# Other places for the small operations of a row block's end among the splits of sweep 2

## The edit

The eight tables of lags get four more columns and other numbers. The part "moments" loses the operation that makes the value for the root, which gets a place of its own ("value"); "root" becomes "recip" and "square", and "rstd" becomes "fix", "rstd" and "shift". The functions `invert` and `newton` are kept for the places that do not belong to a row block's end of sweep 2. In `low`, VectorE no longer waits for the load of the raw slot, only for ScalarE's high part, which itself waits for that load.

```diff
--- before.py
+++ after.py
@@ -54,20 +54,21 @@
 
 
 
-STEP_NAMES = ("aggregate", "out", "relu", "add", "stats", "moments", "sqrt", "root", "rstd", "norm")
+STEP_NAMES = ("aggregate", "out", "relu", "add", "stats", "moments", "value", "sqrt", "recip", "square", "fix", "rstd",
+              "shift", "norm")
 LAGS = [
-    (4, 4, 8, 10, 11, 12, 14, 15, 16, 18),
-    (4, 4, 8, 10, 11, 12, 14, 15, 16, 18),
-    (4, 4, 8, 10, 11, 12, 14, 15, 16, 18),
-    (4, 4, 8, 10, 11, 12, 14, 15, 16, 18),
-    (4, 4, 8, 10, 11, 12, 14, 15, 16, 18),
-    (4, 4, 7, 8, 9, 10, 11, 12, 12, 13),
-    (4, 4, 6, 7, 7, 8, 8, 8, 8, 9),
-    (1, 1, 3, 5, 6, 7, 8, 9, 10, 11),
+    (3, 2, 8, 9, 10, 11, 11, 13, 14, 14, 15, 17, 18, 20),
+    (4, 3, 9, 10, 11, 12, 13, 15, 15, 16, 18, 18, 19, 21),
+    (4, 3, 9, 10, 11, 12, 13, 15, 16, 17, 20, 20, 20, 24),
+    (4, 4, 8, 10, 11, 12, 15, 17, 18, 19, 20, 22, 22, 24),
+    (4, 4, 8, 12, 13, 14, 15, 16, 16, 17, 18, 18, 19, 21),
+    (4, 4, 8, 12, 13, 13, 18, 18, 19, 19, 19, 19, 19, 21),
+    (4, 4, 9, 11, 13, 14, 14, 15, 16, 16, 17, 17, 20, 20),
+    (1, 1, 6, 8, 12, 13, 13, 14, 15, 18, 18, 18, 21, 22),
 ]
 STEP_AT = [{name: LAST[p] + lag for name, lag in zip(STEP_NAMES, LAGS[p])} for p in range(NB)]
 STEPS2 = max(at["norm"] for at in STEP_AT) + 1
-assert all(STEP_AT[p]["rstd"] <= STEP_AT[p + 2]["add"] for p in range(NB - 2))
+assert all(STEP_AT[p]["shift"] <= STEP_AT[p + 2]["add"] for p in range(NB - 2))
 assert all(STEP_AT[p]["norm"] <= STEP_AT[p + 1]["norm"] for p in range(NB - 1))
 
 
@@ -478,7 +479,7 @@
 
             def low(n, to):
                 hi, lo, c = to
-                dve.wait_ge(s_raw[n % RAW_SLOTS], loads(n))
+
                 dve.wait_ge(s_hi, split_count(n))
                 nc.vector.tensor_tensor(lo[:, c], slot(n), hi[:, c].bitcast(F32),
                                         ALU.subtract).then_inc(s_lo, 1)
@@ -507,21 +508,31 @@
             sroot = [root[q][:, JT:2 * JT] for q in range(2)]
             fix = [root[q][:, 2 * JT:3 * JT] for q in range(2)]
 
-            def invert(r, call, q=0):
-                base = call * ROOT_STEPS + 1
+            def reciprocal(r, call, q=0):
                 dve.wait_ge(s_sqrt[q], call + 1)
                 nc.vector.reciprocal(r, sroot[q]).then_inc(s_root[q], 1)
-                dve.wait_ge(s_root[q], base + 1)
+
+            def square(r, call, q=0):
+                dve.wait_ge(s_root[q], call * ROOT_STEPS + 2)
                 nc.vector.tensor_tensor(fix[q], r, r, ALU.mult).then_inc(s_root[q], 1)
 
-            def newton(r, done, call, q=0):
-                base = call * ROOT_STEPS + 1
-                dve.wait_ge(s_root[q], base + 2)
+            def times_value(call, q=0):
+                dve.wait_ge(s_root[q], call * ROOT_STEPS + 3)
                 nc.vector.scalar_tensor_tensor(out=fix[q], in0=fix[q], scalar=-0.5, in1=value[q],
                                                op0=ALU.mult, op1=ALU.mult).then_inc(s_root[q], 1)
-                dve.wait_ge(s_root[q], base + 3)
+
+            def correct(r, done, call, q=0):
+                dve.wait_ge(s_root[q], call * ROOT_STEPS + 4)
                 nc.vector.scalar_tensor_tensor(out=r, in0=fix[q], scalar=1.5, in1=r,
                                                op0=ALU.add, op1=ALU.mult).then_inc(done, 1)
+
+            def invert(r, call):
+                reciprocal(r, call)
+                square(r, call)
+
+            def newton(r, done, call):
+                times_value(call)
+                correct(r, done, call)
 
             def split_weights():
                 dve.wait_ge(s_w_hi, 1)
@@ -564,6 +575,8 @@
                 for t in range(JT):
                     ins = nc.vector.bn_aggr(meanvar[q][:, 2 * t:2 * t + 2], stats[q][:, 6 * t:6 * t + 6])
                 ins.then_inc(s, 1)
+
+            def variance(s, base, q=0):
                 dve.wait_ge(s, base + 3)
                 nc.vector.tensor_scalar(value[q], meanvar[q][:, 1:2 * JT:2], LN_EPS, None, ALU.add)\
                   .then_inc(s_root[q], 1)
@@ -653,6 +666,7 @@
                         statistics(rows(g - 1), s_ln, (g - 1) * LN_STEPS)
                     if v == TURN_DVE["moments"]:
                         moments(s_ln, (g - 1) * LN_STEPS)
+                        variance(s_ln, (g - 1) * LN_STEPS)
                     if v == TURN_DVE["root"]:
                         invert(rstd[0][:, :], (g - 1) * 2 + 1)
                         newton(rstd[0][:, :], s_ln, (g - 1) * 2 + 1)
@@ -693,6 +707,7 @@
                     statistics(rows(h), s_ln, h * LN_STEPS)
                 if m == LAST_DVE["moments"]:
                     moments(s_ln, h * LN_STEPS)
+                    variance(s_ln, h * LN_STEPS)
                 if m == LAST_DVE["invert"]:
                     invert(rstd[0][:, :], h * 2 + 1)
                 if m == LAST_DVE["newton"]:
@@ -718,12 +733,20 @@
                         statistics(rows(i), s_ln2[q], base, q)
                     if at["moments"] == m:
                         moments(s_ln2[q], base, q)
-                    if at["root"] == m:
+                    if at["value"] == m:
+                        variance(s_ln2[q], base, q)
+                    call, _ = end_root(p)
+                    if at["recip"] == m:
                         if p >= 2:
                             dve.wait_ge(s_fin, p - 1)
-                        invert(rstd[q][:, :], *end_root(p))
+                        reciprocal(rstd[q][:, :], call, q)
+                    if at["square"] == m:
+                        square(rstd[q][:, :], call, q)
+                    if at["fix"] == m:
+                        times_value(call, q)
                     if at["rstd"] == m:
-                        newton(rstd[q][:, :], s_ln2[q], *end_root(p))
+                        correct(rstd[q][:, :], s_ln2[q], call, q)
+                    if at["shift"] == m:
                         dve.wait_ge(s_ln2[q], base + 4)
                         nc.vector.scalar_tensor_tensor(out=shift[q][:, :], in0=meanvar[q][:, 0:2 * JT:2], scalar=-1.0,
                                                        in1=rstd[q][:, :], op0=ALU.mult, op1=ALU.mult)\
```

## The program it belongs to

```python
def _cxin_conv(x, a, eps, W, b):          # D = 128, three layers
    ax = a @ x                            # a is 4096 x 4096, x is 4096 x 128
    h = ax + (1.0 + eps[0]) * ax
    for i in range(3):
        h = relu(h @ W[i].T + b[i])
    return h

out1 = _cxin_conv(x,  adj, eps1, W1, b1)
out2 = _cxin_conv(x2, adj, eps2, W2, b2)
x = layernorm(x + concatenate((out1, out2), axis=1) @ Wm.T + bm)

d = sum(adj, axis=1) ** (-0.5)
x = layernorm(x + relu((d[:, None] * adj * d[None, :]) @ x @ W))
```

## Baseline

| what | value |
|---|---|
| median of 3 runs | 617.24 us (616.35 to 617.56) |
| profiled execution: its own time | 617.92 us |
| profiled execution: span in the trace | 616.1 us |
| TensorE matmuls busy | 594.9 us (97%) |
| VectorE busy | 500.8 us (81%) |
| ScalarE busy | 299.8 us (49%) |
| bytes read from HBM | 109.71 MB |
| mean granted TensorE clock | 0.995 of full |

### Its profile

One profiled execution on the slowest core, in us unless ns is written; L12 is line 12 of the kernel. 1 busy time (PEld: TensorE's weight loads), 2 busy tenths in 40 slices (PEclk: granted clock), 3 DMA queues, 4 the chain that ended last, 5 costly groups with the idle time before them and its releaser, 6 DMA issues.

```text
span 616.1 us, 7584 instructions
## 1 busy us (share of the span) xinstructions
PE 594.9 (97%) x2704; PEld 487.5 (79%) x2704; DVE 500.8 (81%) x791; ACT 299.8 (49%) x409; POOL 4.7 (1%) x13
## 2 busy tenths in 40 slices
PE   8999999999999999999999999999999999999982
PEld 5787787888888888888888888888888877888761
DVE  5999999989798868786868586757667986779994
ACT  5644733643454255225522442225644557558874
POOL 0000000000000000000000000000000000000001
PEclk9999999999999999999999999999999999999997
DMA  8965764653455335433533253344475587789931
GB/s 315 336 222 196 223 219 136 194 168 118 137 187 166 125 109 193 142 106 113 189 108 123 92 194 103 103 137 136 143 245 197 200 289 230 266 264 339 323 134 68
DMA packets 32853, 112.30 MB, mean 182 GB/s; under 512 B 3952, under 2 KB 4592, under 8 KB 32816
## 3 DMA queue, kind: packets, MB, share of 16 engines
q1 hardware_dynamic: 31968, 109.73, 52.9%
q0 software_dynamic: 560, 1.84, 0.8%
q10 hardware_dynamic: 288, 0.26, 0.1%
HBM read 109.71 MB, written 2.10 MB: 181 GB/s over the span
## 4 chain that ended last, share of the span: by engine, by line
PE 72%; DVE 16%; issue 5%; DMA 3%; ACT 3%; SPq 1%; DVEq 0%; ACTq 0%
PE sum L738 16%; PE sum L739 16%; PE sum L740 16%; PE ah L738 5%; PE ah L739 5%; PE ah L740 5%; DVE a_lo L483 5%; DVE rowacc L500 3%; DVE x_lo L483 2%; DMA raw<-adj 2%; PE mix L772 2%; PE mlp L754 1%; PE mlp L753 1%; PE mlp L756 1%; DMA part<-x 1%
## 5 line engine op out<-in xcount | busy, mean ns | idle before, releaser
L343 ACT ACTIVATE a_hi<-raw 128x1024 fp32r<-128x1024 f32 x161 | 169.3, 1060 | 214.5 <-PE ah L740 149.5
L483 DVE TENSOR_TENSOR a_lo<-raw,a_hi 128x1024 fp32r<-128x1024 f32 x161 | 195.5, 1221 | 69.1 <-ACT a_hi L343 68.2
L738 PE MATMUL sum<-a_hi,x_hi 128*128 128x512 f32 x512 | 201.3, 393 | 3.2 <-DVE a_lo L483 3.2
L740 PE MATMUL sum<-a_hi,x_lo 128*128 128x512 f32 x512 | 199.4, 389 | 0.0
L739 PE MATMUL sum<-a_lo,x_hi 128*128 128x512 f32 x512 | 199.3, 389 | 0.0
L500 DVE TENSOR_TENSOR rowacc<-rowacc,raw 128x1024 f32<-128x1024 f32 x120 | 146.3, 1219 | 0.1
L738 PEld LDWEIGHTS sum<-a_hi,x_hi 128*128 128x128 f32 x512 | 96.2, 188 | 24.9 <-issue 3.6
L740 PEld LDWEIGHTS sum<-a_hi,x_lo 128*128 128x128 f32 x512 | 96.1, 188 | 20.3
L739 PEld LDWEIGHTS sum<-a_lo,x_hi 128*128 128x128 f32 x512 | 96.2, 188 | 19.6 <-issue 0.2
L738 PE MATMUL ah<-a_hi,hs_hi 128*128 128x512 f32 x132 | 51.6, 391 | 0.1
L483 DVE TENSOR_TENSOR x_lo<-raw,x_hi 128x1024 fp32r<-128x1024 f32 x38 | 45.4, 1219 | 7.7 <-ACT x_hi L343 7.7
(11 more groups left out here) (85 smaller groups left out, 512.1 us busy)
## 6 DMA issues: line engine op xcount, KB each, us to landing
raw<-adj SPq DMA_DIRECT2D x199, 512.0 KB, 3.4
res<-x SPq DMA_DIRECT2D x7, 256.0 KB, 5.4
part<-x SPq DMA_DIRECT2D x7, 256.0 KB, 6.1
out<-res POOLq DMA_DIRECT2D x7, 256.0 KB, 2.3
wts<-weights SPq DMA_DIRECT2D x1, 576.0 KB, 5.4
raw<-adj SPq DMA_DIRECT2D x2, 256.0 KB, 3.6
out<-res SPq DMA_DIRECT2D x1, 256.0 KB, 2.0
res<-x ACTq DMA_DIRECT2D x1, 128.0 KB, 3.4
```

Source lines behind the costliest of these rows:

```text
L343: nc.scalar.activation(hi[:, c], slot(n), ACT.Copy).then_inc(s_hi, 1)
L483: nc.vector.tensor_tensor(lo[:, c], slot(n), hi[:, c].bitcast(F32), ALU.subtract).then_inc(s_lo, 1)
L738: nc.tensor.matmul(acc[:, :], w_hi[:, wc], hi[:, ac], start=first, stop=False)
L740: return nc.tensor.matmul(acc[:, :], w_lo[:, wc], hi[:, ac], start=False, stop=last)
```

## Expected

The prediction took VectorE to be the narrow engine in the last 40 us, holding up TensorE; 3.7 + 0.8 - 1.8 = 2.7 us gained gave 614.5 us, range 612.8 to 617.2 us.

## Timing with the edit

The edit saved 0.8% of the run time.

| what | before | after |
|---|---|---|
| median | 617.4 us (616.35 to 617.75, 4 runs) | 612.3 us (611.91 to 612.7, 4 runs) |
| profiled execution, its own time | 617.92 us | 612.05 us |
| span | 616.1 us | 610.3 us |
| VectorE busy | 500.8 us | 498.8 us |

The ratio is 0.992, with a 95% interval of 0.9903 to 0.9938: the changed kernel is 5.1 us faster by the medians. The two profiled executions stand 5.9 us apart in their own times and 5.8 us in their spans.

What follows compares the result with a forecast made beforehand.

Steps and rivals of the forecast that it cites:

- VectorE is the narrow engine at the end, and work leaves the stretch: In the last 40 us VectorE is narrow; 4.6 us of its work move out of the stretch in which TensorE needs it.
- The stops of TensorE are 4.2 us: TensorE waits seven times for a split, 2.1 us after a_lo and 2.1 us after x_lo; it ends 3.7 us earlier.
- Half a microsecond of waiting stays at the first stop, since little has moved by then: At the first of TensorE's seven stops for splits, 0.5 us of waiting was estimated to stay.
- The last aggregate starts 0.8 us sooner behind the last matmul: The last aggregate, which before starts 0.9 us after the last matmul, should find VectorE idle: 0.8 us gained.
- The tail, from the last aggregate to the last normalisation, loses 1.8 us: Moved work stands before the last relu, add and square root; last normalisation about 8.0 us after the aggregate, not 6.2: 1.8 us lost.
- The dropped wait of the splits removes nothing: VectorE's dropped wait for the load in the splits gains nothing, since ScalarE's part waits for the same load.
- The sum: Whole kernel: 3.7 us from the stops plus 0.8 us at the last aggregate less 1.8 us of tail, 2.7 us gained.
- The danger that I named: Small operations among earlier splits wait for ScalarE and stall VectorE: 1 us won, tail loses 2.5 us, 618.7 us; no own chance.

## Review

### Why the prediction was right in its direction and too small

The main cause first: the changed table lets VectorE reach the last splits of sweep 2 earlier (a split is the subtraction that makes a unit's low part, which TensorE needs before it can start the unit), so TensorE no longer stands still for them. From the point where both kernels are level (the first row block's aggregate, 537.0 us in both traces) TensorE needed 66.84 us to its last matmul before and 60.32 us after. With the new places for the last three row blocks alone it needed 63.85 us (614.57 us in all), with the last five 62.12 us (613.52 us), with all eight 60.32 us (612.3 us). So 2.99 us of the gain on TensorE come with the new places of the last three blocks, which put the adds and statistics of the two blocks before the last behind the last split. The other 3.53 us come with those of the first five blocks, in which much of the small work is done some splits later than it was and the first block's out product two steps earlier.

**VectorE is the narrow engine at the end, and work leaves the stretch.** Right. I reckoned with 4.6 us of work moved behind the last split; VectorE's busy time between the first block's aggregate and the last split fell by 4.33 us (60.09 to 55.76 us), and behind that split it rose by 3.86 us (6.86 to 10.72 us). What I had no term for is VectorE's idle time on the way there, which fell by 3.70 us (4.17 to 0.47 us).

**The stops of TensorE are 4.2 us.** Here the prediction failed: this term was mis-sized. I summed seven stops, in which TensorE waits for a split, from their idle time in the rows and, with 0.5 us left over, had TensorE end 3.7 us earlier; it gained 6.52 us when all of them went. An idle time in these rows counts from the end of a matmul of 0.39 us, but matmuls that are not held start every 0.227 us, each in the middle of the one before. A stop of the kernel before shows it:

```profile
580.78 0.39 PE L739 MATMUL sum<-x_lo,hs_hi 128*128 128x512 f32 x1
581.00 0.40 PE L740 MATMUL sum<-x_hi,hs_lo 128*128 128x512 f32 x1
582.01 0.47 PE L738 MATMUL sum<-x_hi,hs_hi 128*128 128x512 f32 x1 [0.61 <-DVE x_lo L483]
582.32 0.39 PE L739 MATMUL sum<-x_lo,hs_hi 128*128 128x512 f32 x1
```

The row says 0.61 us. From start to start it is 1.01 us where 0.23 us would do: 0.78 us lost. The matmul behind the restart comes after 0.31 us, so 0.08 us more. The seven stops (0.78, 0.69, 0.62, 0.67, 0.61, 0.70 and 1.31 us) add up to 5.4 us in this way, and to 5.9 us with the restarts; a few shorter delays, which the list of waits does not show, bring it to 6.3 us, and the two stretches differ by 6.5 us. A similar ratio appears with the last three blocks' places alone: 2.1 us of idle time went from the rows, and TensorE came 2.99 us sooner. The Trainium skill, "TensorE: Matmul & The Clock Gate", section "Back-to-back issue gap", says that this gap, which it treats apart from the latency of one matmul, is what matters for sustained throughput; the trace agrees that the two differ, with 0.227 us from start to start beside 0.39 us for one. For matmuls of 512 columns the page has about 216 ns as the isolated gap and about 131 ns in a stream of weight loads and matmuls; the 0.227 us measured here, in such a stream, are near the first and far from the second. The Trainium skill, "Perfetto Trace Analysis", section "Identifying the Most-Contended Engine", says that matmul busy time is not a good measure of how close TensorE is to its roofline, since its instructions are pipelined; here its complement, the idle time, misled too: it was too small by a third.

**Half a microsecond of waiting stays at the first stop, since little has moved by then.** Wrong. None stayed, and VectorE has 1.7 us in hand at the last split. I had counted what the late blocks' new places move and not what those of the first three blocks do: with the old places for these three, two stops with 0.9 us of idle time remain and TensorE needs 1.80 us more. At the split of the first stop VectorE is 3.06 us sooner than before (40.60 for 43.66 us behind the first block's aggregate), 2.95 us of it by the first three blocks' new places.

**The last aggregate starts 0.8 us sooner behind the last matmul.** Right: 0.87 us, from 1.29 to 0.42 us between their starts.

**The tail, from the last aggregate to the last normalisation, loses 1.8 us.** Nearly right: 1.49 us. It took 6.90 us before and takes 8.39 us. The last relu on ScalarE starts 2.53 us behind the aggregate's start, not 1.97 us, since a root of another block stands before it, whose value VectorE makes behind an add and statistics. The last add follows the relu's end by 0.48 us, not 0.04 us, because VectorE is busy with small operations of the blocks before. From that add to the last square root it takes 2.94 us, not 2.47 us: more such operations stand between the add and its statistics, while the two normalisations ahead of the square root (3.18 us from 601.73 us) end at about the time at which its value is ready (604.81 us) and cost next to nothing. My 8.0 us, counted from the aggregate's end, were 7.70 us.

**The dropped wait of the splits removes nothing.** Right: with only VectorE's wait for the load taken out of the kernel before, the time was 1.0006 of before (0.9997 to 1.0016).

**The sum.** 3.7 us from the stops, 0.8 us from the last aggregate and 1.8 us lost in the tail made 2.7 us; 6.52 + 0.87 - 1.49 = 5.9 us is what the traces show, and 5.1 us by the medians. The measured 612.3 us lie 0.5 us below my range, whose lower end I had drawn from the idle times too. The danger that I named, that VectorE would stall among the spread operations, did not come: its idle time up to the last split is 0.47 us, where it was 4.17 us.

**A reason that fell.** After the first runs I thought that the earlier out product of the first block, which removes 3.3 us of VectorE's idle time near 543 us, is what takes the first stops away. It does not do so by itself. Put alone into the kernel before, it gained nothing that can be measured (0.9991, 0.9982 to 1.0001): ScalarE ran into the same wait at the next block's relu, VectorE idled 1.6 us there, and its lead of 2.26 us was down to 0.54 us. In the changed kernel the next block's out product is a step earlier too, ScalarE waits 0.82 us there instead of 3.20 us, and the lead lasts: with the first block's out product put back to its old step, VectorE reached the split of the first stop 1.79 us later. TensorE lost only 0.73 us by that, and the time nothing that can be seen (612.02 us), since most of the lead is margin that TensorE does not need. What exactly makes up the other 1.16 us of VectorE's lead, and 1.07 us of TensorE's time, in the first three blocks is open; the third block's reciprocal and square are now behind that split, but no run had the later roots and shifts alone. That the stops go because each small operation has a place of its own was refuted for the first five blocks: with these put together again the time was 611.77 us, and only VectorE's margin at the last split shrank, from 1.7 to 0.6 us.

### What to carry to other kernels

When you size a stop of TensorE, take the distance from start to start of the matmuls around it, less the usual distance, and not the idle time of the row; here that is 0.78 us for a row that says 0.61 us. When an engine feeds another in program order, list the work that stands ahead of its last deliveries and ask of each piece whether it can be done behind them: VectorE reached its last split 8.0 us sooner, with 4.3 us less work ahead of it and 3.7 us less idle time, and that gave 6.5 us on TensorE and cost 1.5 us in the tail. A lead won early is kept only if nothing later couples the engines again, so look for the next wait of the same kind before you count on it; here one such wait took 1.7 of 2.3 us.

### What the runs showed that I had not expected

The start of the program is less steady than its end. In the eight traces the first row block's aggregate starts between 535.37 and 537.03 us, though nothing up to there differs between the kernels but the load wait, while from that mark to the last matmul the two kernels with equal tables differ by 0.16 us (66.84 and 66.68 us). TensorE's waits in the first 20 us differ from trace to trace: its second unit waits 1.65 us for its split in the kernel before and 1.12 us in the one with the small operations together.

A dependent small operation on VectorE seems to cost about 0.12 us more than an independent one, by these two pairs: the square starts 0.04 us behind the end of the reciprocal that it reads (579.54 + 0.17, to 579.75), while a split starts 0.08 us ahead of the end of an add that it does not depend on (577.81 + 0.68, to 578.41). The Trainium skill, "VectorE: DVE Perf Modes", section "The DRAIN you can't avoid", says that an instruction that is not held starts before the earlier one's pipeline is empty; the trace agrees, with these 0.08 us.

```profile
577.81 0.68 DVE L715 TENSOR_TENSOR res<-rowacc,res 128x512 f32<-128x512 f32 x1
...
578.41 1.22 DVE L483 TENSOR_TENSOR x_lo<-raw,x_hi 128x1024 fp32r<-128x1024 f32 x1
...
579.54 0.17 DVE L513 RECIPROCAL rstd<-root 128x4 f32<-128x4 f32 x1
579.75 0.16 DVE L515 TENSOR_TENSOR root<-rstd 128x4 f32<-128x4 f32 x1
```
